# Selective-scan layer with a mixture of experts: a quarter of the states multiplied by C's row on GpSimd, three more inputs of sixteen made by ScalarE, other places for h and for the gated y, and new orders of the pieces

## The diff under test

Of the 16 states, those at places 2, 5, 9 and 12 are now treated otherwise: VectorE's scan writes its result to the slot of `h` in SBUF instead of back to the bank, and GpSimd multiplies that slot in place by C's row. The bank of such a unit may be refilled after the scan; the sum of states waits for GpSimd's product. `h` has four slots instead of three. The gated y no longer has a buffer of its own: it is written over `yT`, and `yT` is therefore refilled only after the output projection (`op`) of the group before. The string of kinds goes from 8 "p", 4 "s" and 4 "c" to 5 "p", 7 "s" and 4 "c". All strings of orders are new; of them one phase of GpSimd's is shown, as it was and as it is.

```diff
@@ -46,11 +46,13 @@
 WROW = 3 * HID
 
 
-KINDS = "pppspcspcpcppcss"
+KINDS = "pspspcsscpcspcss"
+
+TIMES_C_BY = "vvgvvgvvvgvvgvvv"
 
 COMB_DVE = 4
 DA_RING = 5
-H_RING = 3
+H_RING = 4
 DB_BANKS = 3
 C_RING = 4
 C_LEAD = 2
@@ -73,160 +75,166 @@
 
 
...
 POOL_ORDER = (
...
-    ("ln1 C d c d c d C c C d c c S gate0 S c gate1 d d c S c d c ln2 c d S C S S C d c d C c clip0 c S",
-     "d w0 S d C C C clip1 S S w1 C C S C d S S c S C S S d d C C c C d c",),
...
+    ("d c c m1 S C c d ln1 C m0 m0 gate0 c d m1 d c c gate1 m0 d m1 ln2 d m1 m0 c S m0 c m0 S S C c m1 C",
+     "S C S C d S m0 m0 c m1 C m1 d S S m0 c d C c C m1 m0 d m1 m0 m1 S S m1 C clip0 d d m1 C S m0 clip1",
+     "d C d S m0 w0 C m0 S m0 c w1 m1 S S d C m1 c C m1 C c m0 m1 c d",),
...
@@ -460,6 +468,12 @@
     return full * KINDS.count(kind) + KINDS[:n].count(kind)
 
 
+def multiplied_by(engine, j):
+
+    full, n = divmod(j, NS)
+    return full * TIMES_C_BY.count(engine) + TIMES_C_BY[:n].count(engine)
+
+
 def build(nc, x, w_in, w_z, w_conv, w_dt, w_bc, w_out, chan, w_router, b_router,
           w_shared, w_moe, xs0, xs1, ys0, ys1, rows0, rows1, out):
     xs, ys, row_sets = (xs0, xs1), (ys0, ys1), (rows0, rows1)
@@ -525,7 +539,7 @@
         c_wide = sb("c_wide", [P, C_RING, TOK])
         b_wide = sb("b_wide", [P, B_RING, TOK])
         yT = sb("yT", [P, CHUNKS, CH])
-        yz = sb("yz", [P, HALVES, TOK])
+        yz = [yT[:, :, half * P:(half + 1) * P] for half in range(HALVES)]
         x1 = sb("x1", [P, X1_RING, CHUNKS, DM])
         mv2 = sb("mv2", [P, CHUNKS, 2])
         rs2 = sb("rs2", [P, CHUNKS])
@@ -657,6 +671,7 @@
         db_by_act = sem("db_by_act")
         c_loaded = [sem(f"c_loaded{j}") for j in range(C_RING)]
         times_c = sem("times_c")
+        times_c_by_pool = sem("times_c_by_pool")
         y_in_psum = sem("y_in_psum")
         y_emptied = sem("y_emptied")
         yz_ready = sem("yz_ready")
@@ -702,6 +717,30 @@
             else:
                 eng.wait_ge(db_by_pe, HALVES * by_pe(j) + HALVES)
 
+        def wait_for_products(eng, units):
+
+            at_least(eng, times_c, HALVES * multiplied_by("v", units))
+            at_least(eng, times_c_by_pool, HALVES * multiplied_by("g", units))
+
+        def wait_for_product(eng, j):
+
+            if j < 0:
+                return
+            if TIMES_C_BY[j % NS] == "v":
+                eng.wait_ge(times_c, HALVES * multiplied_by("v", j) + HALVES)
+            else:
+                eng.wait_ge(times_c_by_pool, HALVES * multiplied_by("g", j) + HALVES)
+
+        def wait_for_bank(eng, j, half):
+
+            before, part = divmod(HALVES * j + half - DB_BANKS, HALVES)
+            if before < 0:
+                return
+            if TIMES_C_BY[before % NS] == "v":
+                eng.wait_ge(times_c, HALVES * multiplied_by("v", before) + part + 1)
+            else:
+                eng.wait_ge(scan_done, HALVES * before + part + 1)
+
         block = ctx.enter_context(nc.Block())
 
         @block.sync
@@ -733,7 +772,7 @@
             def store_rows(g):
 
                 sp.wait_ge(misc_emptied, misc_at["cT", g])
-                at_least(sp, times_c, HALVES * NS * (g - 1))
+                wait_for_products(sp, NS * max(g - 1, 0))
                 at_least(sp, times_b, of_kind("c", NS * (g - 1)))
                 for part in range(2):
                     sp.dma_start(row_sets[g % 2][part].rearrange("n (c t) -> c n t", c=CHUNKS),
@@ -758,7 +797,7 @@
                 g, n = divmod(j, NS)
                 if n == 0:
                     sp.wait_ge(rows_stored, 2 * 16 * (g + 1))
-                at_least(sp, times_c, HALVES * (j - C_RING + 1))
+                wait_for_product(sp, j - C_RING)
                 sp.dma_start(c_wide[:, j % C_RING], row_sets[g % 2][1, n:n + 1].broadcast_to([P, TOK])
                              ).then_inc(c_loaded[j % C_RING], 16)
 
@@ -774,7 +813,8 @@
                 elif at >= TAIL_TILE + SPARE:
                     sp.wait_ge(down_in_psum, quad_of_routed(at - SPARE - W_RING) + 1)
                 elif at >= TAIL_TILE:
-                    sp.wait_ge(times_c, HALVES * UNITS)
+                    sp.wait_ge(scan_done, HALVES * UNITS)
+                    wait_for_products(sp, UNITS)
                 elif at >= W_RING:
                     sp.wait_ge(down_in_psum, quad_of_routed(at - W_RING) + 1)
                 sp.dma_start(place, w_moe[bass.ds(e, 1)].rearrange("e p f -> (e p) f")).then_inc(loaded, 16)
@@ -917,6 +957,16 @@
                                             bcT[:, g % 2, 0, c, n:n + 1], STATE_EPS, ALU.mult, ALU.add)
                 op.then_inc(dbt_by_pool, 1)
 
+            def multiply_states(j, half):
+                if not 0 <= j < UNITS or TIMES_C_BY[j % NS] != "g":
+                    return
+
+                pool.wait_ge(scan_done, HALVES * j + half + 1)
+                if half == 0:
+                    pool.wait_ge(c_loaded[j % C_RING], 16 * (j // C_RING + 1))
+                pool.tensor_tensor(h[:, j % H_RING, half], h[:, j % H_RING, half], c_wide[:, j % C_RING], ALU.mult
+                                   ).then_inc(times_c_by_pool, 1)
+
             def clip_dt(g, half):
                 pool.wait_ge(dt_open, HALVES * g + half + 1)
                 pool.tensor_scalar(dt_sb[:, g % 2, half], dt_sb[:, g % 2, half], 1.0, DT_MIN, ALU.min, ALU.max
@@ -933,7 +983,7 @@
 
             def gate(g, half):
                 pool.wait_ge(misc_emptied, misc_at[f"yb{half}", g])
-                pool.tensor_tensor(yz[:, half], yz[:, half], sz[:, g % 2, half], ALU.mult).then_inc(yz_ready, 1)
+                pool.tensor_tensor(yz[half], yz[half], sz[:, g % 2, half].rearrange("p (c t) -> p c t", c=CHUNKS), ALU.mult).then_inc(yz_ready, 1)
 
             def scatter(b, c):
 
@@ -988,6 +1038,8 @@
                         clamp(u + CLAMP_LEAD)
                     if name == "d":
                         state_input(u + DB_LEAD)
+                    if name in ("m0", "m1"):
+                        multiply_states(u, int(name[1]))
                     if name == "ln1" and ahead is not None:
                         at_least(pool, misc_in_psum, misc_at["xnT", ahead - 1] if ahead else 0)
                         layer_norm(ahead, xn, x_sb[:, ahead % 4], nm1, rs1, ln1_var, ln1_pow, xn_ready)
@@ -1121,7 +1173,7 @@
                     return
 
                 act.wait_ge(times_b, of_kind("c", j) + 1)
-                at_least(act, times_c, HALVES * j + half + 1 - DB_BANKS)
+                wait_for_bank(act, j, half)
                 rows = dBT[:, j % DBT_RING].rearrange("p c d -> p (c d)")
                 act.activation(input_bank(j, half)[:], rows[:, half * TOK:(half + 1) * TOK], ACT.Copy,
                                bias=STATE_EPS).then_inc(db_by_act, 1)
@@ -1130,7 +1182,7 @@
 
                 act.wait_ge(y_in_psum, PAIRS * (NS * g + NS - 1) + pair + 1)
                 if pair == 0:
-                    at_least(act, misc_in_psum, misc_at["yb1", g - 1] if g else 0)
+                    at_least(act, misc_in_psum, misc_at["op", g - 1] if g else 0)
                 act.activation(yT[:, 2 * pair:2 * pair + 2], p_y[pair][:], ACT.Copy).then_inc(y_emptied, 1)
 
             def router_probabilities(b):
@@ -1221,7 +1273,7 @@
                 if kind == "c":
                     return
                 pe.wait_ge(dbt_by_pool if kind == "p" else dbt_by_act, of_kind(kind, j) + 1)
-                at_least(pe, times_c, HALVES * j + half + 1 - DB_BANKS)
+                wait_for_bank(pe, j, half)
                 for c in range(CHUNKS):
                     mm = pe.transpose(input_bank(j, half)[:, c * P:(c + 1) * P],
                                       dBT[:, j % DBT_RING, c, half * P:(half + 1) * P], ident[:])
@@ -1232,7 +1284,7 @@
                     return
 
                 g, n = divmod(j, NS)
-                pe.wait_ge(times_c, HALVES * (j + 1))
+                wait_for_product(pe, j)
                 for pair in range(PAIRS):
                     if n == 0:
                         at_least(pe, y_emptied, PAIRS * (g - 1) + pair + 1)
@@ -1285,7 +1337,7 @@
                     pe.wait_ge(yz_ready, 2 * (g + 1))
                     for c in range(CHUNKS):
                         for half in range(HALVES):
-                            mm = pe.matmul(bank[:, c * DM:(c + 1) * DM], yz[:, half, c * P:(c + 1) * P],
+                            mm = pe.matmul(bank[:, c * DM:(c + 1) * DM], yz[half][:, c],
                                            wout_sb[:, half], start=half == 0, stop=half == HALVES - 1)
                 if name in ("u0", "u1"):
                     half = int(name[1])
@@ -1385,7 +1437,8 @@
                 elif BEFORE[at] is not None:
                     pe.wait_ge(prod_done, 2 * BEFORE[at] + i + 1)
                 elif BANK_SET[at] == 1:
-                    pe.wait_ge(times_c, HALVES * UNITS)
+                    pe.wait_ge(scan_done, HALVES * UNITS)
+                    wait_for_products(pe, UNITS)
```

(14 more changed lines are left out.)

## What the kernel has to compute

```
x = x + mamba(layernorm(x))        # x: 32 sequences x 256 tokens x 128
x = x + moe(layernorm(x))          # 8 experts, 2 per token, 1 shared expert

# mamba, 256 channels, 16 states, for each sequence:
xc, z = split(x @ in_proj_w.T)
u  = causal_conv4(xc) + conv_b
dt = clip(sigmoid(u @ dt_w.T + dt_b), 1e-4, 1)
B, C = u @ B_w.T, u @ C_w.T        # 16 columns each
for t in range(256):
    dA = exp(clip(dt[t] * A, -5, 5))             # channel x state
    h  = dA * h + dt[t] * B[t] * u[t] + 1e-6     # channel x state
    y[t] = sum_over_states(h * C[t]) + D * u[t]
return (y * silu(z)) @ out_w.T
```

## The kernel as it stood

| quantity | value |
| --- | --- |
| median of 3 runs | 1241.95 us (1241.25 to 1246.44) |
| the profiled execution: time, span | 1242.85 us, 1240.5 us |
| PE busy | 1120.5 us (90%) |
| PE weight loads busy | 955.2 us (77%) |
| VectorE busy | 1113.4 us (90%) |
| ScalarE busy | 896.8 us (72%) |
| GpSimd busy | 892.0 us (72%) |
| mean granted clock of PE | 0.98 of full speed |

### Its profile

The page is one execution under the profiler, slowest core; times in us unless marked ns, Lnnn a source line. Parts: engine busy times, 40 slices in busy tenths (PEclk is TensorE's granted clock), DMA queues, the critical chain, the costliest instruction groups (busy, mean ns, idle before and its releaser), DMA issues.

```text
span 1240.5 us, 25656 instructions
## 1 busy us (share of the span) xinstructions
PE 1120.5 (90%) x8213; PEld 955.2 (77%) x8213; DVE 1113.4 (90%) x1852; ACT 896.8 (72%) x1508; POOL 892.0 (72%) x1177
## 2 busy tenths in 40 slices
PE   7878887899989999999989999999989999899982
PEld 4556666678887878788787988788887988789882
DVE  1999999999999999999999999999999999898432
ACT  3785858477888878687787878778787878785320
POOL 3656475865678895888868895888868885885644
PEclk9899999999999999999999999999999999899997
DMA  6433332356655556466665567556755556768883
GB/s 187 127 108 88 82 85 82 112 157 197 213 164 173 169 186 221 132 182 210 212 180 165 169 182 213 158 173 196 225 175 166 177 180 203 228 209 252 294 274 91
DMA packets 159894, 217.13 MB, mean 175 GB/s; under 512 B 15376, under 2 KB 90000, under 8 KB 159760
## 3 DMA queue, kind: packets, MB, share of 16 engines
q1 hardware_dynamic: 146672, 196.26, 51.5%
q0 software_dynamic: 8192, 16.79, 4.4%
q10 hardware_dynamic: 4896, 2.43, 0.7%
HBM read 186.26 MB, written 29.16 MB: 174 GB/s over the span
## 4 chain that ended last, share of the span: by engine, by line
PE 37%; DVE 21%; issue 16%; POOL 13%; ACT 9%; DMA 3%; POOLq 0%; SPq 0%; DVEq 0%; ACTq 0%
DVE p_db L1481 11%; PE p_y L1242 6%; DVE h L1492 6%; PE p_db L1226 6%; PE p_misc L1251 4%; POOL xs_dram L950 4%; PE p_gu L1402 3%; PE p_gu L1393 3%; ACT dA L1043 3%; POOL ysel L964 3%; PE p_gu L1414 2%; POOL dBT L916 2%; PE p_misc L1306 1%; PE p_misc L1262 1%; PE p_misc L1332 1%
## 5 line engine op out<-in xcount | busy, mean ns | idle before, releaser
L1481 DVE TENSOR_TENSOR_SCAN p_db<-dA,p_db 128x512 f32<-128x512 f32 x512 | 609.6, 1213 | 32.6 <-PE p_db L1226 24.2
L1043 ACT ACTIVATE dA<-dt_sb,A_sb 128x510 f32<-128x510 f32 x512 | 332.0, 711 | 19.8 <-DVE p_db L1481 18.7
L1492 DVE TENSOR_TENSOR h<-p_db,c_wide 128x512 f32<-128x512 f32 x512 | 335.3, 676 | 2.5 <-DMA c_wide<-rows_dram 0.9
L916 POOL TENSOR_SCALAR dBT<-wT,bcT 128x256 f32<-128x256 f32 x512 | 245.4, 479 | 86.3 <-PE p_db L1226 18.4
L1226 PE MATMUL p_db<-ident,dBT 128*128 128x128 f32 x1536 | 229.8, 279 | 51.6 <-DVE h L1492 38.4
L1242 PE MATMUL p_y<-ident,h 128*128 128x128 f32 x2048 | 264.9, 274 | 0.4 <-DVE h L1492 0.4
L1226 PEld LDWEIGHTS p_db<-ident,dBT 128*128 128x128 f32 x1536 | 179.2, 143 | 106.7 <-issue 77.6
L1242 PEld LDWEIGHTS p_y<-ident,h 128*128 128x128 f32 x2048 | 233.8, 142 | 13.3 <-issue 10.0
L950 POOL DMA_INDIRECT xs_dram<-xn,slot x128 | 126.6, 989 | 99.9 <-issue 44.6
L905 POOL TENSOR_TENSOR dBT<-w_sb,b_wide 128x1024 f32<-128x1024 f32 x64 | 151.5, 2367 | 26.8 <-ACT dA L1043 10.5
L964 POOL DMA_INDIRECT ysel<-ys_dram,slot x128 | 123.6, 965 | 53.7 <-issue 33.8
(11 more groups left out here) (211 smaller groups left out, 1588.9 us busy)
## 6 DMA issues: line engine op xcount, KB each, us to landing
c_wide<-rows_dram SPq DMA_DIRECT2D x256, 256.0 KB, 4.0
wring<-w_moe_dram SPq DMA_DIRECT2D x169, 384.0 KB, 4.3
b_wide<-rows_dram SPq DMA_DIRECT2D x64, 256.0 KB, 4.7
xt<-xs_dram SPq DMA_DIRECT2D x41, 256.0 KB, 4.3
ys_dram<-yo SPq DMA_DIRECT2D x34, 256.0 KB
dA<-w_moe_dram SPq DMA_DIRECT2D x12, 384.0 KB, 5.5
x_sb<-x_dram SPq DMA_DIRECT2D x16, 256.0 KB, 4.2
out_dram<-x SPq DMA_DIRECT2D x15, 256.0 KB, 5.4
```

Source lines behind the costliest of these rows:

```text
L916: op = pool.tensor_scalar(dBT[:, j % DBT_RING, c], wT[:, g % 2, c], bcT[:, g % 2, 0, c, n:n + 1], STATE_EPS, ALU.mult, ALU.add)
L1043: act.activation(dst[:, :, 1:], src[:, :, 1:], ACT.Exp, scale=A_sb[:, half, n:n + 1]).then_inc(exp_done, 1)
L1481: dve.tensor_tensor_scan(input_bank(j, half)[:], dA[:, j % DA_RING, half], input_bank(j, half)[:], 0.0, ALU.mult, ALU.add).then_inc(scan_d ...
L1492: dve.tensor_tensor(h[:, j % H_RING, half], input_bank(j, half)[:], c_wide[:, j % C_RING], ALU.mult).then_inc(times_c, 1)
```

## Measured

The edit cost 0.57% of the run time.

| | before | after |
| --- | --- | --- |
| median | 1243.84 us (11 runs, 1240.83 to 1246.44) | 1250.84 us (11 runs, 1247.06 to 1254.73) |
| ratio | | 1.0057, 95% interval 1.0045 to 1.0068 |
| profiled span | 1240.5 us | 1249.8 us |
| VectorE busy | 1113.4 us | 1064.7 us |
| ScalarE busy | 896.8 us | 978.7 us |

The account below looks back on a forecast made before the run. VectorE was taken to bound the dense middle; of its ceiling of 9 us in 120, 2.2 were to come through, 16 us in the middle, with freed banks 20 us in all: 1222 us, between 1197 and 1249 us.

Parts of the forecast that it names:

- VectorE sets the pace: In the dense middle, VectorE was taken to bound the kernel, busy 117.1 of 120 us.
- a quarter of its relief: Of VectorE's ceiling of 9 us in 120, 2.2 us were to reach the end, 16 us in the middle.
- banks that come free earlier: At the scan, banks coming free were to add a little to the middle's 16 us, making 20 us in all.
- The sum: Busy-time account of the 840 us middle: VectorE 64 us less, GpSimd net 52 us more, ScalarE 60 us more.
- the product on GpSimd: In the middle, 95 products by C's row at 1.27 us each, 121 us more busy time on GpSimd.
- GpSimd as the way to the slow side: GpSimd becomes the pace through gaps, late inputs and its product; about 1260 us, chance of slower 0.19.
- the waits that the forecast named behind the product: Slow side: VectorE waits for slots of h and PE for GpSimd's products; no separate size given.
- TensorE's slack: In the middle, PE shows 114.9 of 120 us, but weight loads fill only 100.3, read as some slack.
- ScalarE's three more inputs: In the middle, ScalarE takes 141 input instructions at 0.42 us each, 60 us more.
- The durations of the sum: Product 1.27 us on GpSimd, input 0.42 us on ScalarE; per 120-us window VectorE 108, ScalarE 106, GpSimd 101 us.
- What GpSimd lost ahead of its indirect DMAs: About 0.3 us before each of some 25 indirect DMAs per 120-us window, putting GpSimd really near 109 us.

## Looking back

### Why the prediction was wrong

The forecast was 1222 us, 20 us faster; the kernel came out 7 us slower than the kernel before (1250.84 against 1243.84 us).

**The first step that failed: that VectorE sets the pace, and that about a quarter of its relief, with a little more from banks that come free earlier, 20 us, reaches the end.** VectorE was busy 117.1 of 120 us, which looked like a wall. With the products of four of the sixteen states left out at no cost to any other engine, and the old orders kept, VectorE's busy time fell by 63 us and the kernel's time only by 8.6 us, to 1234.64 us. In the middle of that run eight groups still took 563.5 us (564.3 us in the kernel before), and VectorE's scans waited 15.6 us for TensorE's and 12.5 us for ScalarE's filling of a bank in a window of 560 us, where they had waited 3.7 and 0.3 us. So a busy share of 97% was the mark of an order in which VectorE's work just covered the waits, not of an engine that set the time. The page of before had a sign of it in the chain that ended last (the span followed back from the last instruction, at each step to what it had waited for; shares by engine, then by line).

```profile
PE 37%; DVE 21%; issue 16%; POOL 13%; ACT 9%; DMA 3%; POOLq 0%; SPq 0%; DVEq 0%; ACTq 0%
DVE p_db L1481 11%; PE p_y L1242 6%; DVE h L1492 6%; PE p_db L1226 6%; PE p_misc L1251 4%; POOL xs_dram L950 4%; PE p_gu L1402 3%; PE p_gu L1393 3%; ACT dA L1043 3%; POOL ysel L964 3%; PE p_gu L1414 2%; POOL dBT L916 2%; PE p_misc L1306 1%; PE p_misc L1262 1%; PE p_misc L1332 1%
```

VectorE has 21% of this chain and TensorE 37%. The products (`DVE h L1492`) have 6%; a quarter of them is 1.5%, 19 us, if nothing else moves into their place. That is no less than the forecast's 20 us, so this row alone wouldn't have mended the number: it bounds the gain, and half of the bound came.

**The second step that failed: two terms that the sum had at nothing.** The sum counted the product on GpSimd as busy time, which was a reason to let only a quarter of the relief through, but gave it no price of its own; and the new orders stand nowhere in it. They cost 6.8 and 8.7 us. Of the 27 us between the forecast and the measured change, 11 us are gain that didn't come and 16 us are these two.

**The main cause of the measured outcome** is that the relief of VectorE gives only 8.6 us and is more than paid for in two places. GpSimd's product costs 6.8 us: with it left out of the changed kernel the time fell from 1250.84 to 1244.02 us. The new orders, with three inputs fewer on GpSimd, cost 8.7 us: with the product and most of ScalarE's added inputs both left out, the changed kernel took 1243.35 us, where the old orders with the same places and the same relief of VectorE took 1234.64 us. The sum, -8.6 + 8.7 + 6.8 = 6.9 us, is the measured 7.0 us, with ScalarE's inputs near zero. That it closes is no proof of its own: the run with VectorE's relief alone enters the first two terms with opposite signs and cancels. Each term is known to about 3 us. The 8.7 us are what is left of a difference, and why the new orders cost that much wasn't found. The traces of these two runs show 5.7 us of it in the eight groups of the middle (569.2 against 563.5 us); by the start of the third group the new orders were even 8 us ahead (143.9 against 151.9 us).

**GpSimd as the way to the slow side was named, with too large a price, and its mechanism is shown only in part.** The forecast put a kernel paced by GpSimd's gaps and by its product between scan and sum of states at about 1260 us. The product costs 6.8 us, 7.3 us of the middle (576.1 us with it, 568.8 without). In the changed kernel GpSimd waited 11.1 us for scans ahead of it from 500 to 1060 us, a wait that the kernel before didn't have. But the waits that the forecast named behind the product hardly came: TensorE waited for it 3.3 us in the whole run and never in the middle, and VectorE 2.2 us for slots of `h` from 500 to 1060 us. Which of the other waits carries the 6.8 us isn't shown.

**TensorE's slack was judged from weight loads, and the judgment wasn't needed.** The weight loads fill 100.3 of 120 us, but the matmuls at their median spacings (0.109 us for a 128x128 transposing one, 0.43 us for 128x512) would fill 527 of the 564 us of eight groups, 93%. TensorE had less slack than stated. Yet with 84 us of its matmuls left out, the kernel before took 1249.35 us and the changed one 1250.94 us. Some of this is the clock: with fewer matmuls TensorE was granted 0.93 of full speed and not 0.98 in the first 420 us of the kernel before. But at full speed, in the middle, eight groups still took 564.1 us (564.3 us with all matmuls), so TensorE didn't set the pace either. With VectorE and TensorE both relieved, the kernel before took 1237.69 us.

**ScalarE's three more inputs were costed as work, 60 us in 840, and never as time; that was right.** Leaving most of them out of the changed kernel gave 1250.04 us, inside the noise of 1250.84 us.

**The durations of the sum held.** GpSimd's product took 1.28 us (forecast 1.27), ScalarE's input 0.42 us a piece, VectorE came to 105.0 us in the window (108), ScalarE to 102.3 (106), GpSimd to 100.1 (101). What GpSimd lost ahead of its indirect DMAs was also as forecast, 6.7 us of that window (about 8). A sum of busy times can be right in its terms and say nothing of the end.

**What stays open** is what holds the eight groups at 561 to 569 us once an engine is relieved. The old orders held 563 to 564 us with VectorE, or TensorE, or both relieved; the new orders came down to 561.2 us only with VectorE, ScalarE, GpSimd and TensorE all relieved, and the last of them, 84 us of matmuls, gave 8.0 us of the middle and 16.6 us of the whole. That the written orders pass the wait from engine to engine fits all runs, but isn't shown. No run isolated a single ring of waits, ScalarE and GpSimd weren't relieved under the old orders, and the relief with orders made anew for it wasn't tried. Nor was GpSimd's product tried under the old orders, so whether the 8.7 us are the price of making room for that product in GpSimd's order isn't known.

### What to carry to other kernels

When four engines under fixed orders are each busy for 78 to 97% of the time, the busiest one need not be the wall: ask of the relief first what it gives for free, by leaving the work out, and only then who could take the work. Cap the gain by the share of the moved group in the chain that ended last, not by its busy time, and don't take the cap for the gain: here the cap was 19 us and the relief gave 8.6 us. A change that also rewrites all orders has to be split in the sum: here the orders weighed as much as the gain. And leaving matmuls out can lower TensorE's clock, so look at the granted clock before reading such a run.

### What the runs showed of the hardware

Some small instructions of VectorE grew although they weren't touched. Groups of instructions of the kernel before over the whole run:

```profile
L1551 DVE TENSOR_TENSOR hit<-key,win 128x64 f32<-128x64 f32 x14 | 3.0, 213 | 0.1
...
L1565 DVE TENSOR_TENSOR weight<-top,share 128x8 f32<-128x8 f32 x14 | 2.6, 186 | 0.1
```

and the same two in the changed kernel:

```profile
L1624 DVE TENSOR_TENSOR weight<-top,share 128x8 f32<-128x8 f32 x14 | 10.2, 725 | 0.3
...
L1610 DVE TENSOR_TENSOR hit<-key,win 128x64 f32<-128x64 f32 x14 | 8.8, 626 | 0.2
```

The timeline of the changed kernel shows one of them beside GpSimd (VectorE first, then GpSimd: start, duration, instruction):

```profile
472.10 0.69 DVE L1550 TENSOR_TENSOR h<-p_db,c_wide 128x512 f32<-128x512 f32 x1
472.70 1.32 DVE L1610 TENSOR_TENSOR hit<-key,win 128x64 f32<-128x64 f32 x1
473.95 1.21 DVE L1539 TENSOR_TENSOR_SCAN p_db<-dA,p_db 128x512 f32<-128x512 f32 x1
```

```profile
472.67 1.27 POOL L981 TENSOR_TENSOR w_sb<-dt_sb,u_sb 128x512 f32<-128x512 f32 x1
```

An instruction that takes 0.21 us on average in the kernel before took 1.32 us, and ended 0.08 us after an instruction of GpSimd (dt times u, not one of the moved products) that had started 0.03 us ahead of it. Both of its inputs are in SBUF. VectorE's products and scans, with one input in PSUM, kept 678 and 1214 ns (676 and 1213 before), though GpSimd had 128 products more beside them. The Trainium skill's page "SBUF — State Buffer", section "Who interferes with whom", states that a VectorE instruction with two SBUF inputs contends with a GpSimd instruction that reads SBUF, over ports that are an exclusive lock, that the order of issue decides who blocks, and that one with at most one SBUF input doesn't contend (outside modes in which it uses both ports); by that rule, the trace agrees in both halves. These two groups grew by 13.4 us in the whole run (5.6 to 19.0 us). Which groups grow seems to depend on what falls beside them. In the changed kernel without GpSimd's product the group `weight` was back at 2.2 us, while the group `key<-key,rank`, also with two inputs in SBUF, which takes 206 ns in the kernel before and 246 ns in the changed one, took 647 ns:

```profile
L1594 DVE TENSOR_TENSOR key<-key,rank 128x64 f32<-128x64 f32 x14 | 9.1, 647 | 0.2
...
L1613 DVE TENSOR_TENSOR weight<-top,share 128x8 f32<-128x8 f32 x14 | 2.2, 154 | 0.3
```

VectorE as a whole was busy 1064.7 us in the changed kernel and 1056.4 us without the product, so part of the product's price could come by this way; whether any of it reached the end wasn't measured.

TensorE's clock fell when it had less to do. The kernel before with 84 us of its matmuls left out had a mean granted clock of 0.963 to 0.970 of full speed in its ten runs, the kernel before 0.980 to 0.985 in the 17 runs beside them.
